# Cross-attention of experts and a feed-forward layer: the choices' weights rounded and split from a full PSUM copy, the mean over the deviation made on GpSimd, and a new order of work up to the ninth product

## The chip, the cores and the metric

The kernel runs on one core of one Trainium2 chip. The metric is device time in microseconds (us); lower is better. The engines are TensorE (PE in the rows, PEld its weight loads), VectorE (DVE), ScalarE (ACT), GpSimd (POOL) and SyncE (SP), which issues most of the DMAs.

## What is computed

The sizes are x (16, 64, 128), so 1024 tokens of 128 features; 8 experts with 256 hidden units; 64 choices per token, each with a weight (`ctx_512`) and an expert's number from 0 to 7 (`itok_BxS2xS_0_7`); a feed-forward layer with 384 hidden units and whole-number weights scaled by 1/127.

```
def _L0_xattn_ref(x, weights, ensembles, proj_in, proj_out):
    E = proj_in.shape[0]
    h = jax.nn.relu(jnp.einsum('edi,bsi->bsed', proj_in, x))
    o = jnp.einsum('eid,bsed->bsei', proj_out, h)
    onehot = jax.nn.one_hot(ensembles, E, dtype=x.dtype)
    gate = jnp.einsum('bks,bkse->bse', weights, onehot)
    return jnp.einsum('bsei,bse->bsi', o, gate)
...
x = x + _L0_xattn_ref(_layernorm(x, axis=-1), ctx_512, itok_BxS2xS_0_7, L0_xattn_proj_in, L0_xattn_proj_out)
x = x + _L0_ffn_ref(_layernorm(x, axis=-1), L0_ffn_w_gate, L0_ffn_w_up, L0_ffn_w_down)   # silu(x Wg) * (x Wu), then Wd
```

## The kernel before

**Three matmuls for one product.** All of it is float32. Each operand is split into a high part, rounded to the matmul's input type (`weh`, `nh`, `hh`, `fh`, `chl`), and a low part, the rest (`wel`, `nl`, `hl`, `fl`). A product is then high times high, low weight times high, high weight times low: three matmuls of 128x512 into one PSUM bank (lines 903, 904, 907). ScalarE mostly makes high parts, VectorE the low parts of activations, GpSimd the low parts of weights.

**Steps.** The tokens run along the columns in two halves of 512. For each half the 8 experts come one after another: 16 steps, `n` = 0 to 15. A step has two chunks of the hidden layer, so chunks are `m` = 0 to 31. `first_product(m)` makes a hidden chunk in a bank of `hid`, `hi_hidden(m)` (ScalarE, `hh`) and `lo_hidden(m)` (VectorE, `hl`) split it, and `second_product(m)` adds it to the step's sum in `outp[n % 2]`. The two first chunks are made by quarters from an x that a matmul with a centring matrix has freed of its mean; the half-0 result is rescaled by 1/deviation later on.

**Gates.** `mask(n)` (VectorE) compares the expert numbers `ids` with n and multiplies by the weights in the PSUM bank `chl_ps`, giving `msk`. `gate(n)` (TensorE) sums `msk` over its partitions with a matrix of ones into `gate_ps`, `gate_copy(n)` (ScalarE) copies that to `gbc`, and `apply_gate(n)` (VectorE) multiplies the step's sum by it, into `acc` for n = 0 and else into `gated`, which GpSimd's `accumulate(n)` adds to `acc`. The arrays of choices carry the 64 choices twice, on partitions 0 to 63 and again on 64 to 127: the upper 64 partitions hold the low part of the weights once `chl_ps` is ready, so one matmul with ones adds both.

**Weights of the choices.** For half 0, in the kernel before: ScalarE copies the lower 64 partitions of `cw` into `chl_ps` (`show_choices(0)`), VectorE rounds the upper 64 of `cw` into `chl` (`hi_routing(0)`) and writes the difference of the two into the upper 64 partitions of `chl_ps` (`lo_routing(0)`). All operands but the last output lie in SBUF.

**Layer norm of half 1.** VectorE makes statistics and `veps`, GpSimd the power -1/2 (`reciprocal_root`, `rstd`), VectorE `shift` = -mean times `rstd`, and ScalarE then `xn` from `xt`, `rstd` and `shift` (`normalise`), which TensorE transposes.

**What sets the order.** Each engine runs its own list of calls, written out by hand up to chunk 8, and by a loop over `m` from 9 on; engines meet only at semaphores. The waits that the prediction speaks of: `first_product(m)` waits for `hl` of chunk m-3 (m-4 for m between 4 and 6, since the fourth chunk uses the bank `tr_ps`; chunk 6 waits for `hl` of 2), and on the first chunk of a step of half 0 for GpSimd's `wel`; `second_product(m)` waits for `hh` and `hl` of m, and on a step's first chunk, from step 2 on, for `apply_gate(n-2)`, whose bank it takes; `gate(n)` waits for the mask and for the copy of gate n-1. A DMA queue of SyncE brings, in this order, x by quarters, parts of experts 0 and 1, the choices' weights of half 0, experts 2 and 3, the expert numbers, tokens, expert 4, tokens, experts 5 to 7, the choices' weights and numbers of half 1, the feed-forward weights and the rest of x.

## Time and profile before

| | |
|---|---|
| median of 3 runs | 74.57 us (74.39 to 74.83) |
| the profiled execution: its own time, its span | 74.89 us, 73.10 us |
| TensorE busy | 68.8 us (94% of the span), 359 matmuls |
| VectorE busy | 61.6 us (84%) |
| ScalarE busy | 50.7 us (69%) |
| GpSimd busy | 52.7 us (72%) |
| mean granted TensorE clock | 0.997 of full speed |

The span runs from the first to the last instruction of the profiled execution; its own time is 1.79 us longer. A row's start plus its duration is its end; on VectorE and ScalarE an instruction may start up to 0.1 us before the one ahead of it has ended, so the step from start to start is what one costs. A TensorE row of 0.39 us overlaps the next ones in the same way.

### The profile page before, as it was taken

Reading aid. Unit: us, or ns where it says so; the run is one execution under the profiler, and the core shown is the slowest. Engines: PE = TensorE matmul, PEld = TensorE weight load, DVE = VectorE, ACT = ScalarE, POOL = GpSimd, SP = SyncE. Lnnn points to the kernel's source line nnn. Section 1 sums busy time; section 2 is a strip of 40 time slices with the busy share of each in tenths; the row PEclk is TensorE's granted clock in tenths of the full one; section 3 lists DMA queues with packets and bytes.
Section 4 is the critical chain, followed back from the end, with each engine's and each line's share of the span. In section 5 each row is a group of like instructions: output and inputs, shape, how many; then the busy total and the mean of one; then the engine's idle time right before and its main releaser. Section 6 shows DMA issues by size and latency. Waiting matters only on the chain.

```text
span 73.1 us, 1255 instructions
## 1 busy us (share of the span) xinstructions
PE 68.8 (94%) x359; PEld 55.8 (76%) x359; DVE 61.6 (84%) x141; ACT 50.7 (69%) x108; POOL 52.7 (72%) x59
## 2 busy tenths in 40 slices
PE   5999998999979999999999999999999999999950
PEld 2158875888748787767888888888889999999940
DVE  0035999999999999999987999999998799959770
ACT  1728875997987976799893554698774277889700
POOL 5136669726999749899986293899999578958710
PEclk9999999999999999999999999999999999999998
DMA  0999999970000000000012000000000000002024
GB/s 4 256 309 262 290 387 396 401 288 26 0 0 0 0 0 13 4 0 0 1 40 103 0 0 0 0 0 13 0 0 0 0 0 0 0 0 77 4 72 144
DMA packets 3614, 5.65 MB, mean 77 GB/s; under 512 B 404, under 2 KB 1688, under 8 KB 3608
## 3 DMA queue, kind: packets, MB, share of 16 engines
q1 hardware_dynamic: 3320, 5.31, 21.2%
q10 hardware_dynamic: 288, 0.26, 1.1%
q8 instruction: 3, 0.05, 0.4%
q14 instruction: 3, 0.02, 0.1%
HBM read 5.05 MB, written 0.53 MB: 76 GB/s over the span
## 4 chain that ended last, share of the span: by engine, by line
PE 75%; DVE 8%; DMA 6%; ACT 3%; issue 2%; SPq 2%
PE hid L903 11%; PE hid L907 11%; PE hid L904 11%; PE outp L907 10%; PE outp L904 10%; PE outp L903 10%; DMA cw<-ctx_kt 6%; PE gate_ps L899 5%; DVE hl L714 4%; ACT hh L527 2%; DVE chl_ps L695 2%; PE tr_ps L867 1%; DVE chl L689 1%; SPq L283 1%; SPq L290 1%
## 5 line engine op out<-in xcount | busy, mean ns | idle before, releaser
L527 ACT ACTIVATE hh<-hid 128x512 fp32r<-128x512 f32 x31 | 18.3, 597 | 7.0 <-PE hid L907 6.0
L714 DVE SCALAR_TENSOR_TENSOR hl<-hid,hh 128x512 fp32r<-128x512 f32 x31 | 20.8, 680 | 0.9 <-ACT hh L527 0.8
L384 POOL TENSOR_TENSOR acc<-acc,gated 128x512 f32<-128x512 f32 (+1 forms) x14 | 17.3, 1237 | 5.1 <-DVE gated L725 4.9
L903 PE MATMUL hid<-nh,weh 128*128 128x512 f32 x29 | 12.1, 417 | 0.5 <-DVE hl L714 0.5
L907 PE MATMUL outp<-hl,weh 128*128 128x512 f32 (+1 forms) x32 | 12.3, 384 | 0.0
L904 PE MATMUL outp<-hh,wel 128*128 128x512 f32 (+1 forms) x32 | 12.3, 384 | 0.0
L903 PE MATMUL outp<-hh,weh 128*128 128x512 f32 (+1 forms) x32 | 12.3, 383 | 0.0
L907 PE MATMUL hid<-nl,weh 128*128 128x512 f32 x29 | 11.5, 395 | 0.0
L904 PE MATMUL hid<-nh,wel 128*128 128x512 f32 x29 | 11.3, 391 | 0.0
L521 ACT ACTIVATE gbc<-gate_ps 128x512 f32<-128x512 f32 x16 | 9.5, 591 | 1.4 <-PE gate_ps L899 1.4
L707 DVE SCALAR_TENSOR_TENSOR msk<-ids,chl_ps 128x512 fp32r<-128x512 int32 x15 | 10.0, 675 | 0.0
L725 DVE TENSOR_TENSOR gated<-outp,gbc 128x512 f32<-128x512 f32 (+1 forms) x15 | 9.9, 662 | 0.0
L336 POOL TENSOR_TENSOR wel<-we,weh 128x512 fp32r<-128x512 f32 x5 | 6.5, 1295 | 2.0 <-ACT weh L462 2.0
L903 PEld LDWEIGHTS hid<-nh,weh 128*128 128x128 f32 x29 | 5.4, 188 | 3.0 <-DVE hl L714 1.5
L396 POOL TENSOR_TENSOR fl<-prod,fh 128x256 fp32r<-128x256 f32 x8 | 6.1, 784 | 1.7 <-ACT fh L538 1.6
L903 PEld LDWEIGHTS outp<-hh,weh 128*128 128x128 f32 x32 | 6.0, 188 | 1.3
L904 PEld LDWEIGHTS outp<-hh,wel 128*128 128x128 f32 x32 | 6.0, 188 | 1.3
L907 PEld LDWEIGHTS outp<-hl,weh 128*128 128x128 f32 x32 | 6.0, 188 | 1.2
L899 PE MATMUL gate_ps<-msk,ones 128*128 128x512 f32 x16 | 6.3, 397 | 0.3 <-DVE msk L707 0.3
L907 PEld LDWEIGHTS hid<-nl,weh 128*128 128x128 f32 x29 | 5.4, 188 | 1.5 <-DVE nl L684 0.3
L369 POOL TENSOR_TENSOR rstd<-veps,neg_half 128x4 f32<-128x4 f32 (+1 forms) x5 | 4.5, 898 | 2.2 <-DVE veps L655 2.0
L904 PEld LDWEIGHTS hid<-nh,wel 128*128 128x128 f32 x29 | 5.5, 189 | 0.7
(119 smaller groups left out, 152.8 us busy)
## 6 DMA issues: line engine op xcount, KB each, us to landing
we<-w_experts SPq DMA_DIRECT2D x6, 256.0 KB, 7.0
wf<-w_ffn SPq DMA_DIRECT2D x1, 576.0 KB, 7.8
cw<-ctx_kt SPq DMA_DIRECT2D x2, 256.0 KB, 5.6
ids<-ids_kt SPq DMA_DIRECT2D x2, 256.0 KB, 7.0
xt<-x_tok SPq DMA_DIRECT2D x2, 256.0 KB, 7.5
out_feat<-res SPq DMA_DIRECT2D x4, 128.0 KB, 1.7
we<-w_experts ACTq DMA_DIRECT2D x2, 128.0 KB, 3.2
xf<-x_feat SPq DMA_DIRECT2D x2, 128.0 KB, 3.1
```

The costliest lines, as they stand in the source:

```text
L336: nc.gpsimd.tensor_tensor(wel[:, e, :], we[:, e, :], weh[:, e, :].bitcast(f32), ALU.subtract).then_inc(w_lo, 2)
L384: nc.gpsimd.tensor_tensor(a, before, gated[:, n % 2, c], ALU.add).then_inc(acc_done, 1)
L396: nc.gpsimd.tensor_tensor(fl[:, k, :], prod[:, k % PR, :], fh[:, k, :].bitcast(f32), ALU.subtract).then_inc(fl_pool_ready, 1)
L521: nc.scalar.activation(gbc[:, n % 2, :], gate_ps[:, :], ACT.Copy).then_inc(gbc_ready, 1)
L527: nc.scalar.activation(hh[:, m % HR, :], hid_bank(m)[:, :], ACT.Relu).then_inc(hh_ready, 1)
L707: nc.vector.scalar_tensor_tensor(out=msk[:, n % MR, :], in0=half(ids, h), scalar=float(n % E), in1=chl_ps[:, :], op0=ALU.is_equal, op1=ALU ...
L714: nc.vector.scalar_tensor_tensor(out=hl[:, m % HR, :], in0=hid_bank(m)[:, :], scalar=0.0, in1=hh[:, m % HR, :].bitcast(f32), op0=ALU.max, ...
L725: nc.vector.tensor_tensor(dst, step_sum(n, c), gbc[:, n % 2, c], ALU.mult).then_inc(gated_ready, 1)
L899: nc.tensor.matmul(gate_ps[:, :], ones[:, :], msk[:, n % MR, :], start=True, stop=True).then_inc(gate_done, 1)
L903: nc.tensor.matmul(dst, wh, xh, start=start, stop=False)
L904: nc.tensor.matmul(dst, wl, xh, start=False, stop=False)
L907: return nc.tensor.matmul(dst, wh, xl, start=False, stop=stop)
```

## The change

VectorE's rounding of the choices' weights of half 0 now reads them from PSUM: `show_choices(0)` copies all 128 partitions of `cw` to `chl_ps`, `hi_routing(0)` rounds the upper 64 from there, and `lo_routing(0)` subtracts within the bank. `shift` is made on GpSimd by two multiplications of 128x4 (`less` = -mean, then times `rstd`), in half 1 and again in the second layer norm (`LN2`). The orders of calls up to the ninth first product are new on ScalarE, VectorE and TensorE, and GpSimd makes the low parts of the feed-forward weights (`lo_ffn`) two steps earlier.

```
@@ gpsimd
+            def shift_of_mean(g):
+                r = slice(GROUPS[g].start, GROUPS[g].stop)
+                pool.wait_ge(veps_ready, g + 1)
+                nc.gpsimd.tensor_tensor(less[:, r], mv[:, r, 0], neg_one[:, 0:len(GROUPS[g])],
+                                        ALU.mult).then_inc(less_ready, 1)
+                pool.wait_ge(less_ready, turned_before(g) + 1)
+                pool.wait_ge(rstd_ready, g + 1)
+                nc.gpsimd.tensor_tensor(shift[:, r], less[:, r], rstd[:, r], ALU.mult).then_inc(shift_ready, 1)
...
             reciprocal_root(0)
+            shift_of_mean(0)
             for n in range(1, STEPS - 1):
                 if n > 1 and n + 4 < E:
                     lo_expert(n + 4)
-                if E + 3 <= n < E + 6:
-                    lo_ffn(n - E - 3)
+                if E + 1 <= n < E + 4:
+                    lo_ffn(n - E - 1)
...
                 if n == E + 1:
                     reciprocal_root(LN2)
+                    shift_of_mean(LN2)
@@ scalar
-                    src, rows = cw, slice(0, P // 2)
...
-                nc.scalar.activation(chl_ps[rows, :], half(src, h)[rows, :], ACT.Copy).then_inc(chl_shown, 1)
+                nc.scalar.activation(chl_ps[:, :], half((cw, chl)[h], h), ACT.Copy).then_inc(chl_shown, 1)
...
             hi_hidden(0)
+            show_choices(0)
             hi_hidden(1)
+            hi_expert(2)
             hi_hidden(2)
-            show_choices(0)
-            hi_expert(2)
             hi_hidden(3)
             hi_expert(3)
             hi_hidden(4)
+            hi_hidden(5)
             hi_expert(4)
             gate_copy(0)
-            hi_hidden(5)
             hi_hidden(6)
             gate_copy(1)
             hi_expert(5)
+            hi_routing(1)
             hi_hidden(7)
             gate_copy(2)
             hi_hidden(8)
-            hi_routing(1)
             hi_expert(6)
@@ vector
             def hi_routing(h):
-                dve.wait_ge(cw_in[h], 16)
-                nc.vector.tensor_copy(half(chl, h)[P // 2:P, :], half(cw, h)[P // 2:P, :]).then_inc(chi_ready, 1)
+                dve.wait_ge(chl_shown, h + 1)
+                nc.vector.tensor_copy(half(chl, h)[P // 2:P, :], chl_ps[P // 2:P, :]).then_inc(chi_ready, 1)
...
-                nc.vector.tensor_tensor(chl_ps[P // 2:P, :], half(cw, h)[P // 2:P, :],
+                nc.vector.tensor_tensor(chl_ps[P // 2:P, :], chl_ps[P // 2:P, :],
                                         half(chl, h)[P // 2:P, :].bitcast(f32), ALU.subtract).then_inc(chl_ready, 1)
...
+            lo_hidden(0)
             hi_routing(0)
-            lo_hidden(0)
             lo_hidden(1)
+            lo_routing(0)
             lo_hidden(2)
-            lo_routing(0)
             lo_hidden(3)
             mask(0)
+            lo_hidden(4)
             mask(1)
-            layernorm_stats(0, 0)
-            lo_hidden(4)
+            lo_hidden(5)
             apply_gate(0)
             mask(2)
-            lo_hidden(5)
-            apply_gate(1)
+            layernorm_stats(0, 0)
             lo_hidden(6)
             layernorm_stats(0, 1)
+            apply_gate(1)
             lo_hidden(7)
             mask(3)
-            normalise(0)
             lo_hidden(8)
             apply_gate(2)
@@ tensor
             first_product(2)
+            second_product(0)
             first_product(3)
-            second_product(0)
             second_product(1)
-            second_product(2)
             first_product(4)
             first_product(5)
+            second_product(2)
             gate(0)
             second_product(3)
             first_product(6)
             gate(1)
             first_product(7)
             second_product(4)
+            gate(2)
             second_product(5)
-            gate(2)
             first_product(8)
```

On VectorE, from the second half of expert 0's weights on, the list before read (`chl` rows are the rounding and the difference of the choices' weights, `hl` the low parts of hidden chunks, `msk` the masks, `acc` the first gated sum):

```order
L674 CAST weh<-we 128x256
L689 CAST chl<-cw 64x512
L714 SCALAR_TENSOR_TENSOR hl<-hid,hh 128x512 x3
L695 TENSOR_TENSOR chl_ps<-cw,chl 64x512
L714 SCALAR_TENSOR_TENSOR hl<-tr_ps,hh 128x512
L707 SCALAR_TENSOR_TENSOR msk<-ids,chl_ps 128x512 x2
L647 BN_STATS stats<-xt 128x6 x2
L650 BN_AGGR mv<-stats 128x2 x2
L714 SCALAR_TENSOR_TENSOR hl<-hid,hh 128x512
L725 TENSOR_TENSOR acc<-outp,gbc 128x512
```

The list of the change, in the same place:

```order
L682 CAST weh<-we 128x256
L721 SCALAR_TENSOR_TENSOR hl<-hid,hh 128x512
L697 CAST chl<-chl_ps 64x512
L721 SCALAR_TENSOR_TENSOR hl<-hid,hh 128x512
L702 TENSOR_TENSOR chl_ps<-chl_ps,chl 64x512
L721 SCALAR_TENSOR_TENSOR hl<-hid,hh 128x512
L721 SCALAR_TENSOR_TENSOR hl<-tr_ps,hh 128x512
L714 SCALAR_TENSOR_TENSOR msk<-ids,chl_ps 128x512
L721 SCALAR_TENSOR_TENSOR hl<-hid,hh 128x512
L714 SCALAR_TENSOR_TENSOR msk<-ids,chl_ps 128x512
L721 SCALAR_TENSOR_TENSOR hl<-hid,hh 128x512
L732 TENSOR_TENSOR acc<-outp,gbc 128x512
```

The rounding has moved behind the first low part and the difference one place forward; the statistics have moved behind the third mask, and two more low parts stand ahead of the first gated sum.

On TensorE, from the fourth first product (bank `tr_ps`) on, three rows to a product, before:

```order
L903 MATMUL tr_ps<-nh,weh 128x512
L904 MATMUL tr_ps<-nh,wel 128x512
L907 MATMUL tr_ps<-nl,weh 128x512
L903 MATMUL outp<-hh,weh 128x512
L904 MATMUL outp<-hh,wel 128x512
L907 MATMUL outp<-hl,weh 128x512
L903 MATMUL outp<-hh,weh 128x512
L904 MATMUL outp<-hh,wel 128x512
L907 MATMUL outp<-hl,weh 128x512
L903 MATMUL outp<-hh,weh 128x512
L904 MATMUL outp<-hh,wel 128x512
L907 MATMUL outp<-hl,weh 128x512
```

And in the change, from the same point in time:

```order
L902 MATMUL outp<-hh,weh 128x512
L903 MATMUL outp<-hh,wel 128x512
L906 MATMUL outp<-hl,weh 128x512
L902 MATMUL tr_ps<-nh,weh 128x512
L903 MATMUL tr_ps<-nh,wel 128x512
L906 MATMUL tr_ps<-nl,weh 128x512
L902 MATMUL outp<-hh,weh 128x512
L903 MATMUL outp<-hh,wel 128x512
L906 MATMUL outp<-hl,weh 128x512
L902 MATMUL hid<-nh,weh 128x512
L903 MATMUL hid<-nh,wel 128x512
L906 MATMUL hid<-nl,weh 128x512
```

First and second products alternate now; the second product of chunk 2 comes only after the first products of chunks 4 and 5. The count of matmuls is the same.

On GpSimd, from the low parts of experts 3 to 5 on, before and then in the change (`rstd` is the power, `less` and `shift` the two new multiplications):

```order
L336 TENSOR_TENSOR wel<-we,weh 128x512 x3
L369 TENSOR_TENSOR rstd<-veps,neg_half 128x4
L384 TENSOR_TENSOR acc<-acc,gated 128x512
L336 TENSOR_TENSOR wel<-we,weh 128x512
L384 TENSOR_TENSOR acc<-acc,gated 128x512
```

```order
L339 TENSOR_TENSOR wel<-we,weh 128x512 x3
L372 TENSOR_TENSOR rstd<-veps,neg_half 128x4
L379 TENSOR_TENSOR less<-mv,neg_one 128x4
L383 TENSOR_TENSOR shift<-less,rstd 128x4
L397 TENSOR_TENSOR acc<-acc,gated 128x512
L339 TENSOR_TENSOR wel<-we,weh 128x512
L397 TENSOR_TENSOR acc<-acc,gated 128x512
```

Two small rows stand now between the power and the sum that the low part of expert 6 queues behind.

## Rows read from the trace of the kernel before

**Rows 1.** Busy time by stretch: start:end, length, busy of each engine (instructions), clock, DMA.

```profile
7.04:21.00 13.96, 13.17 (x57) 10.01 (x56) 13.83 (x28) 11.75 (x23) 10.23 (x10) 1.00 0.65 238
...
21.00:57.98 36.98, 36.98 (x178) 30.37 (x179) 35.41 (x77) 26.65 (x53) 30.07 (x26) 1.00 0.03 9
...
57.98:71.00 13.02, 12.55 (x106) 12.35 (x104) 11.02 (x34) 9.00 (x27) 9.48 (x13) 1.00 0.06 19
```

**Rows 2.** TensorE in order of time: start, duration, line, names, shapes, idle before.

```profile
11.81 0.39 PE L907 MATMUL hid<-nl,weh 128*128 128x512 f32 x1
12.51 0.47 PE L899 MATMUL gate_ps<-msk,ones 128*128 128x512 f32 x1 [0.32 <-DVE msk L707]
12.82 0.39 PE L903 MATMUL outp<-hh,weh 128*128 128x512 f32 x1
...
20.13 0.39 PE L907 MATMUL outp<-hl,weh 128*128 128x512 f32 x1
21.00 0.50 PE L903 MATMUL hid<-nh,weh 128*128 128x512 f32 x1 [0.47 <-DVE hl L714]
...
32.05 0.50 PE L903 MATMUL hid<-nh,weh 128*128 128x512 f32 x1
...
48.25 0.40 PE L899 MATMUL gate_ps<-msk,ones 128*128 128x512 f32 x1
```

**Rows 3.** VectorE in order of time, same columns.

```profile
3.68 0.29 DVE L674 CAST weh<-we 128x256 fp32r<-128x256 f32 x1 [3.68 <-DMA we<-w_experts]
...
7.02 0.95 DVE L689 CAST chl<-cw 64x512 fp32r<-64x512 f32 x1 [0.62 <-DMA cw<-ctx_kt]
8.00 1.89 DVE L714 SCALAR_TENSOR_TENSOR hl<-hid,hh 128x512 fp32r<-128x512 f32 x3
9.92 1.14 DVE L695 TENSOR_TENSOR chl_ps<-cw,chl 64x512 f32<-64x512 f32 x1
...
11.69 1.28 DVE L707 SCALAR_TENSOR_TENSOR msk<-ids,chl_ps 128x512 fp32r<-128x512 int32 x2
...
17.06 0.47 DVE L647 BATCH_NORM_STATS2 stats<-xt 128x6 f32<-128x128 f32 x2
...
17.86 0.68 DVE L714 SCALAR_TENSOR_TENSOR hl<-hid,hh 128x512 fp32r<-128x512 f32 x1
...
19.09 1.25 DVE L661 SCALAR_TENSOR_TENSOR shift<-mv,rstd 128x4 f32<-128x4 f32 x1
20.27 0.68 DVE L714 SCALAR_TENSOR_TENSOR hl<-hid,hh 128x512 fp32r<-128x512 f32 x1
...
46.53 0.16 DVE L661 SCALAR_TENSOR_TENSOR shift<-mv,rstd 128x4 f32<-128x4 f32 x1
```

**Rows 4.** GpSimd in order of time.

```profile
9.75 0.74 POOL L331 TENSOR_TENSOR wel<-we,weh 128x256 fp32r<-128x256 f32 x1 [1.19 <-ACT weh L462]
...
18.03 1.02 POOL L369 TENSOR_TENSOR rstd<-veps,neg_half 128x4 f32<-128x4 f32 x1 [0.58 <-DVE veps L655]
19.02 1.30 POOL L384 TENSOR_TENSOR acc<-acc,gated 128x512 f32<-128x512 f32 x1
20.28 1.28 POOL L336 TENSOR_TENSOR wel<-we,weh 128x512 fp32r<-128x512 f32 x1
...
41.64 1.29 POOL L384 TENSOR_TENSOR acc<-acc,gated 128x512 f32<-128x512 f32 x1 [2.08 <-DVE gated L725]
```

**Rows 5.** ScalarE in order of time.

```profile
6.77 1.09 ACT L527 ACTIVATE hh<-hid 128x512 fp32r<-128x512 f32 x2 [0.18 <-PE hid L918]
...
12.62 0.63 ACT L462 ACTIVATE weh<-we 128x512 fp32r<-128x512 f32 x1 [0.48 <-DMA we<-w_experts]
13.16 0.58 ACT L521 ACTIVATE gbc<-gate_ps 128x512 f32<-128x512 f32 x1
...
46.73 0.49 ACT L495 ACTIVATE xn<-y_tok,shift,rstd 128x128 f32<-128x128 f32 x1 [0.64 <-DVE shift L661]
```

**Rows 6.** The issue at 9.06 of half 1's choices' weights: size, us to landing.

```profile
cw<-ctx_kt SPq DMA_DIRECT2D x1, 256.0 KB, 6.9
```

More of the change, by code:

```diff
@@ L105, in xattn_ffn_program @@
         rstd = sb("rstd", [P, 2 * TILES])
+        less = sb("less", [P, 2 * TILES])
         shift = sb("shift", [P, 2 * TILES])
@@ L370, in reciprocal_root, with shift_of_mean @@
                                         ALU.pow).then_inc(rstd_ready, 1)
+            def shift_of_mean(g):
+                r = slice(GROUPS[g].start, GROUPS[g].stop)
+                pool.wait_ge(veps_ready, g + 1)
+                nc.gpsimd.tensor_tensor(less[:, r], mv[:, r, 0], neg_one[:, 0:len(GROUPS[g])],
+                                        ALU.mult).then_inc(less_ready, 1)
+                pool.wait_ge(less_ready, turned_before(g) + 1)
+                pool.wait_ge(rstd_ready, g + 1)
+                nc.gpsimd.tensor_tensor(shift[:, r], less[:, r], rstd[:, r], ALU.mult).then_inc(shift_ready, 1)
             def accumulate(n, c=slice(0, N)):
@@ L485, in show_choices @@
                     act.wait_ge(mask_ready, E)
-                    src, rows = chl, slice(0, P)
-                nc.scalar.activation(chl_ps[rows, :], half(src, h)[rows, :], ACT.Copy).then_inc(chl_shown, 1)
+                nc.scalar.activation(chl_ps[:, :], half((cw, chl)[h], h), ACT.Copy).then_inc(chl_shown, 1)
             def normalise(g, j):
@@ L655, in layernorm_stats @@
                 nc.vector.tensor_scalar(veps[:, r], mv[:, r, 1], EPS, None, ALU.add).then_inc(veps_ready, 1)
-            def normalise(g):
-                dve.wait_ge(rstd_ready, g + 1)
-                r = slice(GROUPS[g].start, GROUPS[g].stop)
-                nc.vector.scalar_tensor_tensor(out=shift[:, r], in0=mv[:, r, 0], scalar=-1.0, in1=rstd[:, r],
-                                               op0=ALU.mult, op1=ALU.mult).then_inc(shift_ready, 1)
             def normalise_tiles(g):
@@ L1033, in _ @@
             second_product(4)
+            gate(2)
             second_product(5)
-            gate(2)
             first_product(8)
```

50 lines of the change are left out of this document (23 added, 27 removed).

## Prediction, made before the changed kernel ran

> **What bounds the kernel now.** I read the busy times by stretch first. From 21.00 to 57.98 TensorE is busy for the whole 36.98 us, and in the last stretch for 12.55 of the 12.6 us up to its end; only from 7.04 to 21.00 does it lack something [rows 1]. The granted clock is 1.00 (the 2.4 GHz level) in all three, so no time hangs on the clock. TensorE's own rows then tell how much is lacking. From the start at 12.82 to the one at 20.13 there are 32 steps, 0.228 us each [rows 2]. The stretch from 7.04 to 21.00 holds 55 matmuls (nine first products, eight second products, four gates), 12.54 us at that pace. So 1.42 us of it are waits, and no change ahead of 21.00 can bring more than that. Two waits make most of it. `gate(0)` could have started at 11.81 + 0.23 = 12.04 and starts at 12.51, and the matmul behind it comes 0.31 after it and not 0.23: 0.55 in all. The first product of chunk 11 could have started at 20.36 and starts at 21.00: 0.64, with another 0.1 behind it for the restart [rows 2].
>
> VectorE's rows name the two causes. `gate(0)` waits for the first mask, which ends 0.68 after 11.69; ahead of it VectorE spent 0.95 on the rounding and 1.14 on the difference of the choices' weights [rows 3]. Chunk 11 waits for `hl` of chunk 8, which ran 20.27 to 20.95, behind a `shift` of 128x4 that took 1.25; the same instruction takes 0.16 at 46.53 [rows 3]. At 19.02 GpSimd began a two-input sum that ended at 20.32, and `shift` ended at 20.34 [rows 3, 4]. Likewise the difference began at 9.92, GpSimd's `wel` held on until 10.49, and from there 0.57 passed until 11.06. I read from this that a VectorE instruction with all inputs in SBUF waits here for a running GpSimd instruction, while the `hl` rows, with one input in PSUM, keep 0.68 beside the same work.
>
> **The choices' weights.** The rounding goes from 0.95 to an instruction that reads PSUM. No row shows that form. Above, the row it replaces bounds it (0.95); below, two casts of 128x256, 0.58 [rows 3]. I take 0.68, the price of the 128x512 rows with a PSUM input. The difference within a bank is bounded by 1.14 and 0.57, and I take 0.68 again. Rows on either side of such an instruction do not overlap (`hl` ends at 9.89, the difference starts at 9.92), so each of the two costs 0.1 beyond that on each side together. VectorE saves 0.27 and 0.46 here, 0.73 in all. ScalarE's copy of 128 partitions in place of 64 costs the same 0.5 per step, as the columns are the same.
>
> The cast of 128x256 took 0.29 from SBUF; twice its columns could take less than 0.58 when nothing disturbs it. The Trainium skill (VectorE: DVE Perf Modes, "Why PSUM operands drop a tier") speaks against this part: a PSUM operand holds an fp32 copy to one element per cycle, where SBUF to SBUF it reaches two. By that rule the new rounding would be slower than an undisturbed old one by up to 256 cycles of 0.96 GHz, an estimate of 0.27 us, and the sum would be 0.3 lower; the row that is replaced is a disturbed one of 0.95, and by it the gain stands.
>
> **The walk up to chunk 11.** ScalarE keeps 6.77 for `hh` of 0 (done 7.37) [rows 5], copies the choices at 7.27 (the weights had landed at 7.02 [rows 3]), then `hh` of 1 at 7.79, expert 2 at 8.3, `hh` of 2 at 8.8 (done 9.4) and of 3 at 9.4 (done 10.0). VectorE: `hl` 0 from 7.40, rounding 8.11, `hl` 1 8.82 to 9.50, difference 9.53, `hl` 2 10.24, `hl` 3 10.84, first mask 11.44 to 12.12, then at 0.60 a piece `hl` 4, mask 1, `hl` 5 up to 13.84. The expert numbers are there by 11.69 at the latest, which would cost 0.25. TensorE starts at 7.04 and has seven products to do, so it comes free at 7.04 + 21 x 0.228 + 0.1 = 11.9, and waits for the mask until 12.25 (the mask's end and the 0.13 seen before 12.51). The next matmul is at 12.56, against 12.82: 0.26 won.
>
> Now the second wait. `apply_gate(0)` needs the copy of gate 0, which stands on ScalarE behind expert 4's weights; these landed at 12.62 and the copy ran 13.16 to 13.74 [rows 5]. That fits 13.84 with 0.1 to spare. Behind it: mask 2 at 14.44, statistics 15.04 (0.62), `hl` 6 15.66, statistics and `veps` 16.26 (0.80, as from 17.06 to 17.86 [rows 3]), `apply_gate(1)` 17.06 to 17.74, `hl` 7 17.66 to 18.34, mask 3 18.26, `hl` 8 18.86 to 19.54. TensorE has 23 steps from 12.56 to the second product of chunk 6, due at 17.80; that one needs `apply_gate(1)`, done at 17.74, so it just fits. Ten steps on, chunk 11 is due at 20.08, with `hl` 8 half a microsecond old. Against 21.00 this is 0.92, and without the restart **1.0 us**. Of that 0.26 is the gate and the rest the `shift` that is gone.
>
> **Behind 21 us.** TensorE has no gap there that a fixed time makes; every start follows the ones before, so the 1.0 stays. VectorE is then 1.4 ahead (`hl` 8 at 18.86 and not 20.27) and TensorE 1.0. Waits for `hl` such as the one at 32.05, where the 0.50 marks a restart [rows 2], are worth 0.15; there are two of that size, and I count one: **0.15**.
>
> **GpSimd's added work.** Two multiplications of 128x4 per layer norm. From 128x256 (0.74) to 128x512 (1.30) [rows 4] the line goes down to 0.19 for no columns, so the pair with its handover is 0.4. Bound below: nothing. Bound above: two power rows, 2.0. In half 1 they sit between the power (from 17.1, done 18.1) and the sum of step 1, behind which `wel` of expert 6 queues, which TensorE needs for chunk 12. Now that ends at 21.56, and chunk 12 starts at about 22.5. In the change: 18.1 + 0.4, the sum 1.26, `wel` 1.3, ends at 21.1; chunk 12 is due at 21.45. So the pair is free up to 0.75. In the second layer norm ScalarE waits for it: `xn` started at 46.73 behind the power (done 46.50) and the VectorE `shift` [rows 3, 5], and behind `xn` stands a gate copy on which the gate of 48.25 waits; a pair of 0.4 delays `xn` by 0.2, and that copy, done at about 47.7, has 0.5 to spare. The two `lo_ffn` that come earlier: the first fills 1.0 of the 2.08 that GpSimd idled before 41.64 [rows 4]; without that cover the sum of step 9 would be 1.0 late, and VectorE needs it only for step 11. The `shift` that leaves VectorE at 46.53 is 0.08 in an engine that TensorE does not wait for.
>
> **The sum.** 1.0 + 0.15 = 1.15 us less. On the profiled execution that is 74.89 - 1.15 = 73.74; that execution lay 0.32 above the median of the runs shown, so for the median 74.57 - 1.15 = **73.4 us**.
>
> **Rivals.** (a) *Half of it: the slack of a tenth is used up.* Three steps fit with 0.1 or less: the copy of gate 0 behind the landing of expert 4, `apply_gate(1)` for chunk 6, and the difference and rounding at 0.68 each. Every tenth that one of them is late is a tenth of TensorE. Landings half a microsecond later, or the two new instructions at their upper bounds (0.27 + 0.46 more), give 1.15 - 0.6: 74.0. For it: these are many narrow fits. Against: the old order had the same landings.
> (b) *Nothing: the saving is given back.* ScalarE now rounds half 1's choices' weights before `hh` of 7. They land at 9.06 + 6.9 = 15.96 [rows 6], and it arrives at 15.6; `hl` 7 bears a landing up to 16.5. At 17.6 the whole gain is gone: 74.5.
> (c) *Slower: small multiplications on GpSimd cost like its small powers.* Both take two tensors of 128x4, and the power took 1.02 [rows 4]; against it speaks that the line of the plain two-input rows leads to 0.19. At a pair price p the first layer norm loses p - 0.75 + 0.1 and the second, where ScalarE sits in the wait for `shift` and holds up the gate copy, p - 0.23 - 0.5 + 0.1. With p = 2.04: 1.4 + 1.4 against 1.15 won, 76.2. It turns from gain to loss at p = 1.2, and is slower by over 0.5% from 1.4, that is at 0.7 for each.
> (d) *The change does not do what it says*, if the two new VectorE instructions are as disturbed as the old: 0.73 less saved there, which is (a).
>
> **How the numbers follow.** A measurement of this kernel can tell about 0.5% (0.37 us) from no change. Forecast (72.9 to 73.9, centre 73.4): 0.52. Better than it, up to all of the 1.42 and the later waits (72.7): 0.04. Rival (a) with (d), 73.9 to 74.3: 0.20. Rival (b), 74.2 to 74.8: 0.12. Rival (c), 74.95 to 76.2: 0.12. Faster by over 0.5% (below 74.2): 0.52 + 0.04 + 0.18 = 0.74; within 0.5%: 0.14; slower: 0.12. The range 72.8 to 74.4 leaves out (c), half of (b) and a little above the bound. The forecast's own range is 72.9 to 73.9.
>
> **What would show it.** The rounding and the difference at 0.6 to 0.7 each; the first gate at 12.1 to 12.4 and chunk 11 without a wait at 20.0 to 20.2; TensorE busy without a gap behind it, each later start 1.0 to 1.2 earlier; `less` and `shift` at 0.1 to 0.3 each; the sum of step 9 not later than now. Wrong would be a new wait of TensorE between the first gate and 20 us for `gated`, `hl` 7 or `wel` of 6, a wait of ScalarE for `cw` near 16, or `shift` rows near 1 us on GpSimd.

## The result, and the profile after

The changed kernel takes 74.12 us (median of 16 runs) against 74.57 of the kernel before (median of 16), a ratio of 0.9936 [0.9916, 0.9956]: 0.45 us faster, with an interval of about 0.3 to 0.6. The forecast was 1.15 us less, 73.4 us. The sign held, and so did the wide range of 72.8 to 74.4; but 74.12 lies outside the forecast's own 72.9 to 73.9, and the size was more than twice what came. The two profiled executions differ by much more than the medians, 74.89 and 73.89 us, so the walk had the profile nearly right and the ordinary executions wrong. That gap is what most of the experiments are about. A few executions over 1.5% above the fastest of their kernel, here one at 75.36, are left out of every ratio, but not of the medians and ranges.

Busy time by stretch of the changed kernel, cut at the start of the same three products as in [rows 1]:

```profile
7.00:20.24 13.24, 13.20 (x55) 10.10 (x56) 12.81 (x28) 10.99 (x22) 9.58 (x12) 1.00 0.70 254
20.24:57.10 36.86, 36.86 (x182) 30.51 (x180) 34.97 (x75) 26.84 (x54) 30.89 (x28) 1.00 0.04 9
57.10:69.90 12.80, 12.40 (x105) 12.20 (x102) 10.82 (x34) 8.99 (x27) 9.34 (x13) 1.00 0.06 18
```

The first stretch is 0.72 us shorter than in [rows 1], the second 0.12, at the same clock; the last 0.14 of the 0.98 come behind it. TensorE in order of time:

```profile
9.66 0.40 PE L906 MATMUL outp<-hl,weh 128*128 128x512 f32 x1
10.10 0.50 PE L902 MATMUL hid<-nh,weh 128*128 128x512 f32 x1
...
12.05 0.40 PE L906 MATMUL outp<-hl,weh 128*128 128x512 f32 x1
12.28 0.40 PE L898 MATMUL gate_ps<-msk,ones 128*128 128x512 f32 x1
...
17.55 0.39 PE L906 MATMUL hid<-nl,weh 128*128 128x512 f32 x1
17.86 0.47 PE L902 MATMUL outp<-hh,weh 128*128 128x512 f32 x1
...
20.01 0.39 PE L906 MATMUL outp<-hl,weh 128*128 128x512 f32 x1
20.24 0.39 PE L902 MATMUL hid<-nh,weh 128*128 128x512 f32 x1
...
31.92 0.39 PE L902 MATMUL outp<-hh,weh 128*128 128x512 f32 x1
```

`gate(0)` and chunk 11 now follow the matmul ahead of them by the plain 0.23, where [rows 2] had 0.70 and 0.87. Two small waits are new: chunk 4 at 10.10 (0.44 behind its forerunner, for the `wel` of expert 2) and the second product of chunk 6 at 17.86 (0.31, for `gated`). VectorE and GpSimd, same columns:

```profile
7.27 0.69 DVE L721 SCALAR_TENSOR_TENSOR hl<-hid,hh 128x512 fp32r<-128x512 f32 x1 [0.91 <-ACT hh L542]
7.99 0.69 DVE L697 CAST chl<-chl_ps 64x512 fp32r<-64x512 f32 x1
...
9.44 0.71 DVE L702 TENSOR_TENSOR chl_ps<-chl_ps,chl 64x512 f32<-64x512 f32 x1
...
11.38 0.68 DVE L714 SCALAR_TENSOR_TENSOR msk<-ids,chl_ps 128x512 fp32r<-128x512 int32 x1
...
17.08 0.68 DVE L732 TENSOR_TENSOR gated<-outp,gbc 128x512 f32<-128x512 f32 x1
...
18.88 0.68 DVE L721 SCALAR_TENSOR_TENSOR hl<-hid,hh 128x512 fp32r<-128x512 f32 x1
```

```profile
9.31 1.43 POOL L334 TENSOR_TENSOR wel<-we,weh 128x256 fp32r<-128x256 f32 x2 [0.98 <-ACT weh L478]
...
18.24 0.20 POOL L379 TENSOR_TENSOR less<-mv,neg_one 128x4 f32<-128x4 f32 x1
18.52 0.20 POOL L383 TENSOR_TENSOR shift<-less,rstd 128x4 f32<-128x4 f32 x1
18.67 1.30 POOL L397 TENSOR_TENSOR acc<-acc,gated 128x512 f32<-128x512 f32 x1
```

The rounding takes 0.69 and the difference 0.71 although the `wel` of 9.31 runs beside the latter; GpSimd's two multiplications take 0.20 each. These three prices are as forecast. ScalarE's two new places:

```profile
15.59 0.64 ACT L492 ACTIVATE chl<-cw 128x512 fp32r<-128x512 f32 x1
...
46.07 0.49 ACT L510 ACTIVATE xn<-y_tok,shift,rstd 128x128 f32<-128x128 f32 x1 [1.07 <-POOL shift L383]
```

It rounds half 1's weights without a wait for their landing, and waits for GpSimd's `shift` at 46.07 with no loss behind it.

### The profile page after: what moved, and what is told of

Same layout as the page of the kernel before. It is cut to its first block, busy times and chain, and to the rows that moved or that the text cites. A ratio compares the mean times of both kernels' runs of the same rounds, so it can differ in the third digit from the quotient of the medians.

```text
span 72.1 us, 1259 instructions
## 1 busy us (share of the span) xinstructions
PE 68.6 (95%) x359; PEld 56.3 (78%) x359; DVE 60.0 (83%) x139; ACT 50.1 (70%) x108; POOL 52.8 (73%) x64
## 4 chain that ended last, share of the span: by engine, by line
PE 93%; POOL 1%; ACT 1%; DVE 1%; issue 0%
PE hid L902 13%; PE hid L906 13%; PE hid L903 13%; PE outp L902 12%; PE outp L906 12%; PE outp L903 12%; PE gate_ps L898 5%; PE outp L843 4%; PE tr_ps L866 2%; PE tr_ps L848 1%; POOL wel L327 1%; PE gate_ps L848 1%; PE chl_ps L903 1%; PE chl_ps L906 1%; PE chl_ps L902 1%; PE tr_ps L884 1%
```

## The experiments

All kernels but those named "after" are edits of the kernel before. The measure that the profiles give best is the **stretch**: from the start of chunk 2's first product to the start of the last matmul. Its first and last rows, in the kernel before and then in the changed one:

```profile
7.04 0.50 PE L903 MATMUL hid<-nh,weh 128*128 128x512 f32 x1
...
70.22 0.30 PE L907 MATMUL outp<-fl,wfh 128*128 128x256 f32 x1
```

```profile
7.00 0.50 PE L902 MATMUL hid<-nh,weh 128*128 128x512 f32 x1
...
69.20 0.30 PE L906 MATMUL outp<-fl,wfh 128*128 128x256 f32 x1
```

So it was 63.18 in the kernel before and 62.20 in the changed one. What lies ahead of chunk 2 (6.6 to 7.8 us) varies between executions of one kernel, by the landing of `xf` and by how long TensorE's weight loads stay near 0.3 us instead of 0.19 there. The time less the start of chunk 2 is the stretch and 4.67 to 4.73 more in all of them. A ratio compares a kernel with executions of the kernel before that were taken beside it; their medians were 74.56 to 74.65 in the later sets, so medians of different sets can differ by 0.1 for that alone.

| kernel | median us (range, runs) | ratio to before [95%] | profiled us | chunk 2 | stretch |
|---|---|---|---|---|---|
| before | 74.57 (74.09–74.94, 16) | 1 | 74.89 | 7.04 | 63.18 |
| before_again | 74.51 (74.31–74.70, 12) | 0.9984 [0.9963, 1.0005] | 74.48 | 6.64 | 63.16 |
| before_neg_one | 74.74 (74.23–75.41, 12) | 1.002 [0.9978, 1.0061] | 74.91 | 7.00 | 63.18 |
| before_e2_late | 74.83 (74.55–75.45, 11) | 1.0049 [1.0018, 1.0081] | 75.28 | 7.38 | 63.22 |
| before_swap | 75.04 (74.48–76.09, 12) | 1.0061 [1.0025, 1.0098] | 74.60 | 6.73 | 63.20 |
| before_cw_late | 76.17 (75.85–76.40, 6) | 1.0217 [1.0179, 1.0255] | 75.91 | 7.34 | 63.89 |
| before_warm8 | 74.79 (74.37–75.25, 12) | 1.002 [0.9995, 1.0046] | 74.37 | 7.08 | 62.61 |
| before_cw_early | 74.75 (74.09–75.20, 12) | 1.002 [0.9989, 1.005] | 74.76 | 7.52 | 62.56 |
| before_shift_pool | 74.30 (73.67–76.17, 12) | 0.9933 [0.9896, 0.997] | 73.67 | 6.82 | 62.17 |
| before_pool_warm8 | 74.40 (74.08–74.62, 12) | 0.9971 [0.9953, 0.999] | 74.61 | 7.76 | 62.16 |
| pool_cw_early | 74.38 (73.94–75.00, 12) | 0.9985 [0.9952, 1.0017] | 74.68 | 7.73 | 62.26 |
| pool_swap | 74.41 (74.14–74.89, 12) | 0.9994 [0.9965, 1.0023] | 74.36 | 6.90 | 62.77 |
| after | 74.12 (73.54–75.36, 16) | 0.9936 [0.9916, 0.9956] | 73.89 | 7.00 | 62.20 |
| after_again | 74.10 (73.73–74.53, 12) | 0.9967 [0.9937, 0.9997] | 74.36 | 7.33 | 62.34 |
| after_warm8 | 74.50 (74.00–74.91, 12) | 0.9979 [0.995, 1.0008] | 74.50 | 7.54 | 62.28 |
| after_round_sbuf | 74.48 (73.97–75.25, 12) | 0.998 [0.9946, 1.0015] | 74.08 | 7.01 | 62.38 |
| after_e2_late | 74.45 (73.97–74.86, 12) | 0.998 [0.9957, 1.0003] | 74.86 | 7.65 | 62.53 |
| after_cw_early | 74.37 (73.98–75.08, 12) | 0.9995 [0.9958, 1.0033] | 75.08 | 7.45 | 62.93 |
| after_ln2_dve | 74.74 (74.18–76.08, 12) | 1.0011 [0.9979, 1.0044] | 75.00 | 7.27 | 63.06 |
| after_shift_dve | 75.15 (74.64–75.59, 12) | 1.0077 [1.0042, 1.0111] | 74.64 | 6.66 | 63.30 |

**The two kernels once more (before_again, after_again).** No edit.

> The kernel before once more, unchanged. Theory L: expert 2 lands at another time than the 7.8 of the first profile, and no start of TensorE follows it, since ScalarE rounds it only at 9.06; first gate at 12.5 and chunk 11 at 21.0 again within 0.1, time within 0.2 us of before. Theory D: the same starts, and no matter when expert 2 lands.

> The changed kernel once more, unchanged. Its profile showed ScalarE waiting for the landing of expert 2 until 8.60 us and chunk 4's first product at 10.10 in place of the walk's 9.9. Theory L (landings): the start of chunk 4 follows that landing from run to run, so this profile shows the wait again, of another size, and the start of chunk 11 moves with it; the time is 0.3 to 0.6 us below the kernel before. Rival theory D (draws): the two first profiles were just a long run of before and a short one of the change, the stalls inside are the same in each run, and this profile repeats every start up to chunk 11 within 0.1.

The stretches repeat to 0.02 and 0.14 us, and the two medians are 0.41 apart, while the ratio of after_again gives 0.25. So the missing half is not an accident of the first set of runs.

**Expert 2 one transfer later (before_e2_late, after_e2_late).**

```diff
-            load_expert(2)
-            load_expert(3)
             load_choices(0)
+            load_expert(2)
+            load_expert(3)
```

> The kernel before with the same edit in SyncE's queue (expert numbers of half 0 ahead of experts 2 and 3). Theory L: ScalarE reaches expert 2 only at 9.06, so a landing at 8.6 to 8.8 costs nothing and one at 9.3 some 0.2, of which the wait of the first gate (0.47) takes back all: within 0.2 us of before. A rival in which any later landing costs both kernels the same gives 0.6 to 0.9 us here too.

> The changed kernel with one edit in SyncE's queue: the expert numbers of half 0 are loaded ahead of experts 2 and 3, so expert 2 lands some 0.9 us later and expert 3 about as before. Theory L: chunk 4's first product waits for the low part of expert 2, at 10.8 to 11.0, nothing behind takes it back, and the time is 0.6 to 0.9 us above the changed kernel, so above the kernel before. Theory D or any cause behind 12 us: the wait behind chunk 4 is absorbed by the waits further on, 0.2 us at most.

In the changed kernel chunk 4 then waits 0.41 for `wel` at 11.12, and the stretch grows by 0.2 to 0.3; in the kernel before it does not grow at all (63.22). The changed order is exposed to that landing, but less than was expected, and both medians rose alike (0.26 and 0.34). It is not what halved the gain.

**The shift by itself (before_shift_pool, after_shift_dve), and the new rounding taken back (after_round_sbuf).** The first puts `less` and `shift` on GpSimd in both layer norms, in the old order, and leaves the rest of the change out:

```diff
             reciprocal_root(0)
+            shift_of_mean(0)
...
+                    shift_of_mean(LN2)
...
-            normalise(0)
...
-                if m == 25:
-                    normalise(LN2)
```

The second is the change with `normalise` on VectorE, its place behind `mask(3)` and at m = 25:

```diff
             reciprocal_root(0)
-            shift_of_mean(0)
...
-                    shift_of_mean(LN2)
...
             mask(3)
+            normalise(0)
             lo_hidden(8)
...
+                if m == 25:
+                    normalise(LN2)
```

The third is the change with rounding and difference from `cw` in SBUF:

```diff
-                nc.vector.tensor_copy(half(chl, h)[P // 2:P, :], chl_ps[P // 2:P, :])
+                nc.vector.tensor_copy(half(chl, h)[P // 2:P, :], half(cw, h)[P // 2:P, :])
...
-                nc.vector.tensor_tensor(chl_ps[P // 2:P, :], chl_ps[P // 2:P, :],
+                nc.vector.tensor_tensor(chl_ps[P // 2:P, :], half(cw, h)[P // 2:P, :],
```

> The kernel before with one part of the change: minus mean over deviation made by GpSimd's two small multiplications, in both layer norms; order and rounding as before. I read two things apart: the stretch from the first matmul of chunk 2 to the last matmul of the kernel (63.2 us in both traces of before, 62.2 and 62.3 in those of the change), and what lies ahead of chunk 2 (6.6 to 7.3). Theory S (the stretch is as the walk has it, and what the medians lack lies ahead of chunk 2): stretch 62.4 to 62.5, since the wait of chunk 11 goes (0.64 and a restart of 0.1) and the one of the first gate stays. Rival theory B (the change gives back part of its gain behind 7 us in ordinary runs): the median is nearer to before than that stretch says.

> The changed kernel with that part undone: VectorE makes shift, behind the fourth mask as before. If the shift was what held chunk 11, the stretch from chunk 2 to the last matmul goes up by 0.7 to 63.0. But the power now ends at 18.25 and GpSimd's sum would run 18.25 to 19.55, so the shift on VectorE ends at 19.6, hl 8 at 20.3 and chunk 11, due at 20.24, is late by a tenth: stretch 62.3 to 62.5. The second is what I expect; then the order, and not the engine of the shift, takes that wait away.

> The changed kernel with the other part undone: the choices' weights of half 0 rounded and subtracted from SBUF, in the new order. If a VectorE instruction with all inputs in SBUF waits for a running GpSimd one, the difference (begins 9.5) waits for the low part of expert 2 that runs from 9.3, takes 1.0 to 1.2 in place of 0.71, and the first gate comes 0.2 to 0.4 later, the stretch from chunk 2 on is 62.5 to 62.7. If the source does not matter, rounding and difference take 0.6 to 0.7 as in the changed kernel and the stretch stays 62.2 to 62.3.

The kernel with the shift alone had the whole gain in its profile: a stretch of 62.17, chunk 11 without a wait at 19.80, 12.98 us after chunk 2. With the shift back on VectorE the stretch was 63.30 and the median 0.8% above the kernel before, where 62.3 to 62.5 had been expected; what was expected of chunk 11 held nearly (no wait, 13.42 us after chunk 2), and the loss lies behind it. Taking the rounding from PSUM back cost 0.04 to 0.18 of stretch, less than expected. Its two VectorE rows:

```profile
8.20 0.42 DVE L698 CAST chl<-cw 64x512 fp32r<-64x512 f32 x1
...
9.38 0.96 DVE L704 TENSOR_TENSOR chl_ps<-cw,chl 64x512 f32<-64x512 f32 x1
```

Beside GpSimd's `wel` the difference is slower by 0.25, a little less than expected, but the rounding is faster by 0.27. Together they take 1.38 against 1.40 in the change, and from `hl` of chunk 0 to the first mask VectorE needs 4.11 us in both. TensorE in before_shift_pool, at the first gate and at chunk 11:

```profile
11.78 0.40 PE L913 MATMUL hid<-nl,weh 128*128 128x512 f32 x1
12.01 0.39 PE L905 MATMUL gate_ps<-msk,ones 128*128 128x512 f32 x1
...
19.57 0.39 PE L913 MATMUL outp<-hl,weh 128*128 128x512 f32 x1
19.80 0.39 PE L909 MATMUL hid<-nh,weh 128*128 128x512 f32 x1
```

Chunk 11 was to be expected; that the *first gate* has no wait either, 6 us before any `shift`, was not. It was the first sign that more than the edit differed between the two profiles.

**A tensor and a memset more (before_neg_one).** The kernel before with `neg_one`, `less` and one memset, unused.

> The kernel before with nothing but the two small tensors of the change, the minus ones filled by one more GpSimd memset of 128x4, and neither is used. Stretch from chunk 2 on: 63.2 as before. What it tests is what lies ahead of chunk 2: if the change made its start later (0.4 by the medians) by the added memset or the shifted addresses, the median here is 0.3 to 0.4 above before; if not, within 0.1.

No effect can be told: 63.18, and an interval of the ratio that holds 1.

**The second layer norm's shift back on VectorE (after_ln2_dve).** In after_shift_dve the stretch up to chunk 11 was 13.42, as in the change, and 0.9 was lost behind it. This one leaves the first shift on GpSimd.

```diff
                     reciprocal_root(LN2)
-                    shift_of_mean(LN2)
...
+                if m == 25:
+                    normalise(LN2)
```

> The change, with the second layer norm's -mean/std back on VectorE; the first one's stays on GpSimd. Theory V (a VectorE instruction with all its operands in SBUF waits out a GpSimd instruction that runs, and the second layer norm's then costs what it cost with both on VectorE): shift takes 0.9 to 1.0 us at about 45.4 instead of 0.16, TensorE waits 0.3 to 0.6 us for hl at about 46.9, nothing changes before; 62.6 to 62.9 us from chunk 2 to the last matmul and a median 0.4 to 0.6 above the change, at 74.5 to 74.7. Rival (the loss of 0.9 us behind chunk 11 with both on VectorE came from the first one's place, whose 0.68 us VectorE never made up): shift again 0.9, but no wait near 46.9, 62.2 to 62.4 and a median within 0.2 of the change.

The first theory, at every place it named; the stretch of 63.06 is 0.16 above the top of its range. GpSimd, VectorE and TensorE:

```profile
45.80 1.01 POOL L366 TENSOR_TENSOR wfl<-wff,wfh 128x384 fp32r<-128x384 f32 x1
```

```profile
45.86 0.97 DVE L675 SCALAR_TENSOR_TENSOR shift<-mv,rstd 128x4 f32<-128x4 f32 x1
46.76 0.68 DVE L727 SCALAR_TENSOR_TENSOR hl<-hid,hh 128x512 fp32r<-128x512 f32 x1
```

```profile
46.69 0.39 PE L914 MATMUL outp<-hl,weh 128*128 128x512 f32 x1
47.49 0.50 PE L910 MATMUL hid<-nh,weh 128*128 128x512 f32 x1 [0.41 <-DVE hl L727]
```

`shift` begins 0.06 us behind the start of a GpSimd instruction and ends with it; it takes 0.8 longer than in [rows 3], `hl` is late by that, and TensorE waits. In [rows 3] the same instruction cost 0.16, at 46.53, when GpSimd stood between two instructions:

```profile
45.46 1.04 POOL L369 TENSOR_TENSOR rstd<-veps,neg_half 128x4 f32<-128x4 f32 x1 [1.28 <-DVE veps L655]
46.71 1.30 POOL L384 TENSOR_TENSOR acc<-acc,gated 128x512 f32<-128x512 f32 x1 [0.22 <-DVE gated L725]
```
The change moved `lo_ffn` into that place, so with the new GpSimd order the second shift *must* leave VectorE: one part of the change mends what another would break. The stretch is 0.7 to 0.9 longer than in the change. This is most of the loss of after_shift_dve (63.30) too: TensorE waits 0.37 there in the same place, while its first `shift`, on VectorE in the new order, took 0.68 at 18.71 and made TensorE wait nowhere.

**More multiplications of constants ahead of x (before_warm8, after_warm8, before_pool_warm8).**

```diff
-    WARM = 6
+    WARM = 8
```

> The kernel before with eight multiplications of constants ahead of the first one on x in place of six. In the profiles so far such a multiplication steps by 0.42 us from 0.76, so eight end near 4.1 us, behind the landing of x's quarters in nearly every execution seen (2.4 to 3.5), and TensorE has no idle stretch before its work on x. Chunk 2 then starts at 7.1 to 7.4 us in every kernel of this set; its spread from execution to execution should shrink. Theory F (what the medians lack lies ahead of chunk 2): with 67.85 us behind that start, as in its two profiles, the median is 75.1 (74.9 to 75.3). Theory B (it lies in the stretch behind chunk 2, which ordinary executions of a changed kernel run longer than the profiled ones): the same here, since both theories agree on this kernel.

> The change, with eight multiplications of constants ahead of x's in place of six. Both theories: chunk 2 at 7.1 to 7.4 and 62.2 to 62.4 us from it to the last matmul in the profile. F: with 66.95 us behind chunk 2 the median is 74.2, which is 0.8 to 1.0 us under the kernel before with the same eight. B: the distance between the two medians stays as it was with six, 0.4 to 0.5 us, at 74.6 to 74.7.

> The kernel before with -mean/std on GpSimd alone, and eight multiplications of constants in place of six. F: chunk 2 at 7.1 to 7.4, median 74.1 to 74.2, 0.9 to 1.0 us under the kernel before with eight. B: 0.2 to 0.4 us under it (it was 0.2 to 0.3 with six), at 74.8.

Neither theory had it. The two changed kernels kept their stretches, and the kernel before fell from 63.2 to 62.61 with nothing edited behind chunk 2. The medians are then 0.29 (change) and 0.39 (shift alone) under it, and the stretches 0.33 and 0.45: here profile and medians agree. What differed was the choices' weights: they had landed before VectorE came to them (`chl<-cw` at 6.43, without a wait), where the four other profiles of that order have it at 7.02 to 7.33, waiting.

**The landing of the choices' weights (before_cw_early, after_cw_early, pool_cw_early, before_cw_late).** From ScalarE's queue, behind its two loads, or behind expert 2 in SP's:

```diff
-            load_weights_of_choices(0)
...
+            act.dma_start(half(cw, 0), half(ctx_kt, 0)).then_inc(cw_in[0], 16)
```

```diff
-            load_weights_of_choices(0)
             load_expert(2)
+            load_weights_of_choices(0)
```

> The kernel before, with the weights of the first half's choices (cw, 256 KB) loaded from ScalarE's queue behind its two loads of expert parts, instead of from SP's queue behind two more parts; nothing else moves. Theory C (the landing of cw decides the stretch behind chunk 2 in the kernel before): cw lands by 6.3, VectorE rounds it at 6.1 to 6.5 without a wait, the difference behind it takes 0.70 and not 1.14 us, chunk 11 waits 0.3 us less, and 62.5 to 62.7 us lie between chunk 2 and the last matmul in place of 63.2. Since ordinary executions have had the early landing in part already, the median falls by 0.1 to 0.3, to 74.3 to 74.5. Theory F (what the medians lack lies ahead of chunk 2 in the changed kernels alone): the stretch may shorten the same way, but then the median falls by the whole 0.55, to 74.0.

> The change, with cw's first half loaded from ScalarE's queue as in before_cw_early. C: its stretch does not hang on that landing (ScalarE copies cw at 7.1 at the earliest): 62.2 to 62.4 us from chunk 2 to the last matmul, median 74.0 to 74.2, which is 0.2 to 0.4 under before_cw_early. F: the distance to before_cw_early stays at 0 to 0.1, since before_cw_early has then gained its 0.55.

> The kernel before with -mean/std on GpSimd alone, and cw's first half from ScalarE's queue. C: 62.1 to 62.3 us behind chunk 2, as in its two profiles (landing at 6.2 and 7.2), median 74.0 to 74.2, the same as after_cw_early within 0.15. F: the same stretch, and a median of 74.2 to 74.4, unchanged against before_shift_pool.

> The kernel before, with cw's first half behind expert 2 in SP's queue instead of ahead of it. C: it lands at 7.2 to 7.8 in every execution, VectorE waits for it with hl of chunk 0 behind it in its order, the difference takes 1.14 us, and 63.2 to 63.7 us lie behind chunk 2; the median rises by 0.3 to 0.7, to 74.9 to 75.3, and an execution near 73.9, as the kernel before has, is no longer among them. F: cw's landing is not what tells ordinary executions from profiled ones; the stretch is 63.2 and the median within 0.2 of the kernel before.

Early: 62.56 and 62.26. Late: 63.89, and a median 1.6 us up, where 0.3 to 0.7 had been expected; the stretch accounts for 0.7 of that, the rest is not explained. The median of before_cw_early did not follow its stretch down (74.75, where 74.3 to 74.5 was expected of the one theory and 74.0 of the other); its profile has chunk 2 at 7.52, and the third issue delays ScalarE's first calculation from 2.94 to 3.41. All three kernels with that issue have chunk 2 at 7.45 to 7.73 in the profile and medians 0.17 to 0.25 above what the first theory said, so these medians can't decide between the theories. In after_cw_early an expert's part landed late (ScalarE waited 1.06 for it at 7.52) and its stretch of 62.93 says little.

**Rounding and `hl` of chunk 0 exchanged (before_swap, pool_swap).**

```diff
-            hi_routing(0)
             lo_hidden(0)
+            hi_routing(0)
```

> The kernel before with two VectorE instructions exchanged: the rounding of the choices' weights (chl from cw) stands behind hl of chunk 0 instead of ahead of it. No transfer moves. Theory C: whatever the landing, hl of chunk 0 starts at its earliest and the rounding finds cw landed; 62.5 to 62.8 us lie from chunk 2 to the last matmul in the profile, in place of 63.2, and the median stays within 0.2 of the kernel before (74.4 to 74.7), since ordinary executions have had this already. Theory F (ordinary executions have the stretch of the profiled ones, and the changed kernels start chunk 2 later): the same stretch, and the median follows it down by 0.4 to 0.6, to 74.0 to 74.2.

> The kernel before with -mean/std on GpSimd and the same exchange. Both theories: its stretch is 62.2 already, with nothing left that the exchange could take out (chunk 11 has no wait); 62.1 to 62.3 us and a median of 74.1 to 74.4, within 0.15 of before_shift_pool. If the exchange also shortens the wait of the first gate or chunk 4, 0.1 less.

The stretch was expected at 62.5 to 62.8 and was 63.20 though nothing waited for the landing any more; with the shift on GpSimd 62.77 where 62.2 was expected. So the landing is not the cause itself; what counts is when VectorE comes to the difference. The rows of VectorE and GpSimd show it, first of before_cw_early:

```profile
9.87 0.70 DVE L695 TENSOR_TENSOR chl_ps<-cw,chl 64x512 f32<-64x512 f32 x1
```

```profile
10.22 1.63 POOL L330 TENSOR_TENSOR wel<-we,weh 128x256 fp32r<-128x256 f32 x2 [1.17 <-ACT weh L461]
```

and of before_swap:

```profile
9.70 1.04 DVE L695 TENSOR_TENSOR chl_ps<-cw,chl 64x512 f32<-64x512 f32 x1
```

```profile
9.44 1.89 POOL L331 TENSOR_TENSOR wel<-we,weh 128x256 fp32r<-128x256 f32 x2 [1.37 <-ACT weh L462]
```

Two instructions race. The `wel` of expert 2 starts 2.64 to 2.72 us after chunk 2 in all eleven profiles counted here. Where VectorE's difference starts first (0.24 to 0.35 ahead: before_warm8, before_cw_early, before_shift_pool, before_pool_warm8, pool_cw_early), it takes 0.70, the first gate does not wait, and the stretch is 62.6, or 62.2 with the shift on GpSimd. Where GpSimd starts first (0.15 to 0.26 ahead: before, before_again, before_neg_one, before_e2_late, before_swap, pool_swap), it takes 1.04 to 1.15, the first mask starts 4.58 to 4.65 instead of 3.74 to 3.76 us after chunk 2, and the stretch is 63.2, or 62.77.

Of these 0.9 us the longer difference is only 0.34 to 0.45. The other half is that the difference starts later, 2.81 to 2.97 us after chunk 2 instead of 2.35 to 2.40: with an early landing the rounding is over before `hl` of chunk 0 can start, with a late one, or behind that `hl` in before_swap, it takes VectorE's time behind it. The two halves came together in every profile of this order, so no run says what the race alone costs. The landing of the weights, counted from chunk 2, puts VectorE on one side or the other; an execution with a late `x` has an early landing by that count, so part of what it loses ahead of chunk 2 it wins back. In what follows, the early and the late side mean both halves.

| stretch | early side (difference first) | late side (GpSimd first) |
|---|---|---|
| order of before | 62.56, 62.61 | 63.16 to 63.22 |
| and the shift on GpSimd | 62.16, 62.17, 62.26 | 62.77 |
| the change, rounding and difference from SBUF | (no profile) | 62.38 |
| the change | no race: its difference reads PSUM, 62.20 to 62.34 | |

Read down, the shift is worth 0.4; read across, the early side is worth 0.6. The change takes no part in the race: its difference reads PSUM and keeps 0.71 beside the running `wel`. But that is not what brings its gain. after_round_sbuf lost the race (GpSimd 0.34 ahead, weights landed only about 0.2 behind the start of chunk 2) and still had 62.38, 0.4 less than pool_swap on the same side. By these profiles, one of each, the new orders of calls are worth 0.4 on the late side, and the PSUM source 0.04 to 0.18.

And the medians: before_swap has the profile of the kernel before, 63.20, and its order holds it to the late side, but its median is 0.4 us higher than that of the kernel before beside it, by a ratio of 1.0061 [1.0025, 1.0098], and its fastest run is 74.48, while the kernel before had runs of 73.87 to 74.0 in four of the five later sets. With 63.2 of stretch such a run would need chunk 2 at 6.0 to 6.1, and no profile had it ahead of 6.64. With 62.6 it needs 6.6 to 6.7, which is also what the same sum gives for the fastest run of before_swap (6.59) and of the change (6.65). And in the profiles of after and after_again the same load, in the same place of the queue, had landed about 0.4 and 0.6 us ahead of chunk 2, which is near the 0.5 to 0.7 of the early-side profiles with that queue; the late-side ones of before have it from 0.1 ahead to 0.5 behind. The likeliest reading is that a share of the ordinary executions of the kernel before is on the early side, where none of its profiles was. No trace of such an execution was kept, so this is argued and not shown.

## Why the prediction was right and wrong

*Right, in the profile.* The rounding (0.68 forecast, 0.69), the difference (0.68, 0.71), the pair on GpSimd (0.4 forecast; 0.48 from the start of `less` to the end of `shift`), no wait for half 1's weights, `apply_gate(1)` just in time for chunk 6 (it is 0.08 late), chunk 11 without a wait 13.24 us after chunk 2 (13.04 forecast), 0.98 off the stretch against 1.15. The shares differ: the walk had 1.0 up to chunk 11 and 0.15 behind it, the profile 0.72 and 0.26, so later starts were 0.8 to 1.0 earlier and not 1.0 to 1.2. The first gate came at 12.28, forecast 12.25, but not by its mask: chunk 4 had waited for the `wel` of expert 2 and the mask was there. That wait was not in the walk. Rival (c), small multiplications at the price of powers, is out: 0.20 each.

*Wrong: the step from the profiled execution to the median.* The text took 1.15 from the sum against one execution and subtracted it from the median as well (74.57 - 1.15), as if every execution of the kernel before had the rows of the one profiled. The terms that don't carry over are the 0.27 and 0.46 on the two VectorE instructions. 0.95 and 1.14 were not fixed prices of this kernel: the rounding took from 0.42 (before_again) to 0.97 in the profiles of the old order, and where it took 0.74 to 0.85 with an early landing it delayed nothing; the difference took 0.70 in five profiles. The walk itself had read the cause off the rows (GpSimd's `wel` held on until 10.49, and the difference ran 0.57 from there), and did not ask how near the two starts were: 9.75 and 9.92 [rows 3, 4]. A wait that begins 0.17 us on the wrong side of another engine's start is not a fixed cost, in a kernel whose landings vary by half a microsecond. Against an execution on the early side the change is worth 62.6 - 62.3 = 0.3, against one on the late side 0.8 to 1.0, and the measured 0.45 lies between them. What the profiles show is the two sides and their prices; that ordinary executions mix them is the inference made above.

So the sentence in the prediction that spoke against the new rounding held, though it costs the median nothing that can be told, since the difference wins it back. Without a disturbance the rounding takes 0.42 for 64x512 from SBUF (before_again at 7.15, after_round_sbuf at 8.20) and 0.69 from PSUM, 0.27 more. The estimate by the Trainium skill (VectorE: DVE Perf Modes, "Why PSUM operands drop a tier") was the same 0.27, and these runs agree with it. The prediction set it aside because the row that was replaced read 0.95.

*Mis-shared.* Up to chunk 11, 0.26 was put down to the gate and the rest to the shift. The experiments give the shift 0.4 of the profile's 1.0, and the other 0.6 to leaving the late side, which in the change is the work of the new orders more than of the PSUM source. In the new order the first shift could even have stayed on VectorE (after_shift_dve, 13.42 to chunk 11 against 13.24 to 13.45 in the change). Rounding, difference and new order bring no time beyond the early side: before_shift_pool and before_pool_warm8 have the shorter stretch up to chunk 11 (12.98 and 12.99), the change the shorter one behind it (48.9 to 49.0 against 49.2), and the sums are equal.

*Rival (a)*, half of it with 74.0, came closest in time, but for another reason. Its tight fits cost next to nothing: the two instructions are at their forecast, the copy of gate 0 came without a wait, and `apply_gate(1)` cost chunk 6 0.08 us.

*Open.* No profile of the unchanged kernel shows the short stretch, so whether and how many of its ordinary executions have it can't be read, only inferred. No trace of an ordinary execution excludes the rival, that chunk 2 starts later in the changed kernel than in the one before; against it speaks that in the profiles chunk 2 starts nearly alike, at 7.09 on average in the seven kernels with six constant multiplications and the old `shift` and order, and at 7.20 in the seven with six that are named "after". From 74.57 = chunk 2 + stretch + 4.69 and chunk 2 at the 7.1 to 7.2 that the changed kernel's medians give by the same sum (74.12 and 74.10 with 62.20 and 62.34), the mean stretch is about 62.7 to 62.8, an estimate. That the profiled executions fall on the late side so often may come from the profiling or from chance; this was not settled. The same sum puts chunk 2 at 7.4 for before_shift_pool if all its executions had 62.17. But that kernel races too: with as many executions at pool_swap's 62.77 it gives 7.1 again, an estimate.

No kernel of the set beats the change by more than the measurement can tell. The shift alone, a tenth of the edit, is as fast as all of it in the profile (62.17), with ratios of 0.9933 to 0.9985 in its three forms without the exchange; what the rest buys is that the landing of the choices' weights hardly matters, at the price of a new wait for expert 2.

## What to carry to other kernels

Before a saving from a profile is taken off a median, ask of each row that another engine has lengthened how far its start is from that of the instruction that disturbs it; if that is less than the scatter of what feeds them, price the change against both orders of the two, and profile the kernel before twice or three times. Here a small VectorE instruction with two SBUF inputs cost up to the rest of what GpSimd was running (0.97 and 1.25 us in place of 0.16). Moving it to GpSimd took that away; a PSUM operand did too, but cost the rounding as much as it won the difference. When GpSimd's work is moved, look at what it now lies beside.

## What the runs showed that was not expected

- A 128x4 multiplication on GpSimd takes 0.20 us beside 1.02 for the power of the same size, and the second of a dependent pair starts 0.08 to 0.30 behind the end of the first.
- The disturbance of VectorE and GpSimd goes both ways: the two `wel` of 128x256 take 1.43 us beside instructions with a PSUM operand, 1.63 or 1.74 behind a difference that is already running, and 1.89 when they start ahead of it.
- Ahead of chunk 2 the same TensorE instructions take from 2.95 to 4.06 us with a granted clock of 1.00 throughout: weight loads there are 0.19 or about 0.3 us long, and the change to the shorter had come by 3.7 us in before_swap and only at 6.6 in after_again. Part of the spread is waiting for `xf`.
- With eight constant multiplications in place of six, chunk 2 started at 7.08 to 7.76, not the 7.1 to 7.4 expected, and the medians rose by 0.1 to 0.4.
